# Weights fetched one layer ahead, constants behind the first norm, result stored by groups

**Profile.** One profiled execution on the slowest core, in us unless ns is written; L12 is line 12 of the kernel. 1 busy time (PEld: TensorE's weight loads), 2 busy tenths in 40 slices (PEclk: granted clock), 3 DMA queues, 4 the chain that ended last, 5 costly groups with the idle time before them and its releaser, 6 DMA issues. The chain is left out here.

```text
span 3569.1 us, 52991 instructions
## 1 busy us (share of the span) xinstructions
PE 2607.3 (73%) x20644; PEld 1545.1 (43%) x20644; DVE 2097.8 (59%) x4142; ACT 1361.3 (38%) x2355; POOL 580.0 (16%) x581
## 2 busy tenths in 40 slices
PE   3777769999969959986887997578878962444361
PEld 2444526666734424443443443445553540222250
DVE  4888824444458635545654543568772225999756
ACT  3555515555522212222323442257841321444321
POOL 1323410000000023323431000011113011000003
PEclk9888859999979979997988998779988985777665
DMA  2000000000000010000000002000010111000010
GB/s 79 1 2 1 2 6 7 4 4 7 1 1 1 1 62 2 1 2 13 11 5 1 1 1 79 12 10 10 8 29 27 28 39 30 1 1 1 19 53 24
DMA packets 40834, 51.89 MB, mean 15 GB/s; under 512 B 9163, under 2 KB 30740, under 8 KB 39444
## 3 DMA queue, kind: packets, MB, share of 16 engines
q1 hardware_dynamic: 38548, 44.39, 3.9%
q0 software_dynamic: 2048, 4.20, 0.4%
HBM read 39.39 MB, written 9.18 MB: 14 GB/s over the span
## 5 line engine op out<-in xcount | busy, mean ns | idle before, releaser
L121 POOL TENSOR_TENSOR l_rstd<-l_moments,w-1_minus_half 128x4 f32<-128x4 f32 x104 | 117.6, 1131 | 1671.4 <-DVE l_moments L115 1649.4
L1197 DVE TENSOR_REDUCE l_top<-l_p_score 128x4 f32<-128x1024 f32 x64 | 78.3, 1224 | 223.9 <-PE l_p_score L983 223.9
L1402 PE MATMUL l_p_gate<-l_h_t,w_wg 128*128 128x512 f32 x400 | 209.0, 605 | 0.0
L1425 PE MATMUL l_p_out<-l_hidden,w_wd 128*128 128x512 f32 x400 | 204.4, 594 | 3.0 <-DVE l_hidden L1695 2.9
L2886 DVE SCALAR_TENSOR_TENSOR l_mix<-l_decay,l_cb 128x1024 f32<-128x1024 f32 x128 | 169.2, 1336 | 44.5 <-ACT l_decay L2772 42.0
L800 DVE TENSOR_REDUCE l_top<-l_ring 128x8 f32<-128x1024 f32 x128 | 150.7, 1220 | 67.1 <-PE l_ring L616 66.8
L2772 ACT ACTIVATE l_decay<-l_p_ring 128x1024 f32<-128x1024 f32 x128 | 130.2, 1031 | 147.7 <-PE l_p_ring L2660 146.3
L334 ACT ACTIVATE l_probs<-l_probs,l_minus_top 128x128 f32<-128x128 f32 x512 | 156.8, 393 | 53.4 <-DVE l_minus_top L404 53.4
L1695 DVE TENSOR_TENSOR l_hidden<-l_act_out,l_p_spread 128x512 f32<-128x512 f32 x128 | 85.7, 685 | 128.9 <-ACT l_act_out L1523 128.7
L3137 PE MATMUL l_p_s<-w-1_ident,l_z 128*128 128x128 f32 x128 | 29.2, 423 | 179.6 <-ACT l_z L3176 179.6
L127 DVE TENSOR_SCALAR l_h<-x_res,l_moments,l_rstd 128x128 f32<-128x128 f32 (+1 forms) x384 | 112.4, 355 | 44.2 <-POOL l_rstd L121 43.9
(11 more groups left out here) (476 smaller groups left out, 6287.6 us busy)
## 6 DMA issues: line engine op xcount, KB each, us to landing
l_c_t<-in_ctx_t SPq DMA_DIRECT2D x24, 256.0 KB, 2.7
l_rows_in<-l_zero SPq DMA_DIRECT2D x1, 2432.0 KB
l_tile_h<-l_rows_in SPq DMA_DIRECT2D x38, 64.0 KB
l_rows_out<-l_tile_y SPq DMA_DIRECT2D x38, 64.0 KB, 1.5
x_res<-in_x SPq DMA_DIRECT2D x1, 2048.0 KB, 7.4
w_mask<-in_mask SPq DMA_DIRECT2D x1, 2048.0 KB, 9.2
w_wg<-in_l2f_wg SPq DMA_DIRECT2D x1, 2048.0 KB
w_wu<-in_l2f_wu SPq DMA_DIRECT2D x1, 2048.0 KB
```

Source lines behind the costliest of these rows:

```text
L121: return nc.gpsimd.tensor_tensor(rstd[:, :], moments[:, :, 1], minus_half[:, 0:moments.shape[1]], ALU.pow)
L1402: nc.tensor.matmul(p_gate[k % 2][:, :], w["wg"][:, s, :], h_t[:, g % 4, :], start=True, stop=True)\
L1425: nc.tensor.matmul(p_out[:, :], w["wd"][:, s, :], hidden[:, k % 4, :], start=(s == 0), stop=(gated and s == steps - 1)).then_inc(down, 1)
```

**Timings so far.**

- median of 3 runs: 3554.74 us (3553.4 to 3560.43)
- the profiled execution: its own time / its span: 3570.89 / 3569.1 us
- busy PE, DVE, ACT, POOL (share of the span): 73%, 59%, 38%, 16%
- starts of acts 1, 2, 3 (first load issued): 1262.28, 2205.57, 2967.99 us
- first transposes of layer 0 (PE, L2594): 33.88 us
- median from issue to landing, load of 256 KB (context block): 2.7 us
- the same, store of the 2,048 KB result: 7.1 us
- spacing of load issues in `load`: 0.47 us
- DMA rate in 2208 to 2232 us (act 2's loads): 285 GB/s

**Computes.**

```
x = x + L0_attn(norm(x))      # 0  state space (convolution, scan, gate)
x = x + L0_xattn(norm(x), c)  # 1  8 heads, own and context keys
x = x + L0_ffn(norm(x))       # 2  16 experts, gated, by groups
x = x + L1_attn(norm(x))      # 3  16 heads, causal, latent
x = x + L1_xattn(norm(x), c)  # 4  16 heads, key mask, biases
x = x + L1_ffn(norm(x))       # 5  8 experts, top 2
x = x + L2_attn(norm(x))      # 6  1 head
x = x + L2_xattn(norm(x), c)  # 7  16 heads, relative bias from a table
x = x + L2_ffn(norm(x))       # 8  7 routed experts and a shared one
x = x + L3_attn(norm(x))      # 9  16 heads, sparsemax over 32 patterns
x = x + L3_xattn(norm(x), c)  # 10 1 head, drop mask
x = x + L3_ffn(norm(x))       # 11 quantized product
```

**Patch.** Each layer gets its own loads. While layer p runs, SyncE issues the loads of layer p+1 (`at.fetch`), and the tensors of even and odd layers lie at opposite ends of the memory, weights and work buffers alike. Layer 0 starts on the first group of x; the other 28 blocks are loaded behind its weights. Some constants move behind the first norm; in layer 7 the table is part of the weights fetched during layer 6, and its four flips stand between the first transposes and projections. Layer 11 stores each group of the result as it is finished.

```diff
+FIRST_LOADS = 8
     def sbuf(self, name, shape, dtype=F32):
-        return self.ctx.enter_context(self.nc.sbuf_tensor(f"{self.name}_{name}", shape, dtype))
+        return self.ctx.enter_context(self.nc.sbuf_tensor(f"{self.name}_{name}", shape, dtype, side=self.side))
...
 # attention16_biased (layer 7)
                     sp.dma_start(c_t[:, :], ctx_t[:, j * GROUP * T:(j + 1) * GROUP * T]).then_inc(ctx_in, 16)
+                    if j == 0:
+                        at.fetch(sp)
...
+                flip(0)
                 turn_h(0)
+                flip(1)
                 queries(0)
+                flip(2)
                 keys(0)
+                flip(3)
                 value_rows(0)
                 pe.wait_ge(v_ready, 1)
+                pe.wait_ge(setup, 2)
...
                 norm_stats(0)
+                nc.vector.memset(ones_own[:, :, :], 0.0)
                 norm_apply(0)
+                nc.vector.memset(v_own[:, :, :], 0.0).then_inc(setup, 1)
+                dve.wait_ge(setup, 1)
+                for r in range(4):
+                    nc.vector.memset(ones_own[:, r, HD * r:HD * (r + 1)], 1.0)
+                for n in range(4):
+                    dve.wait_ge(flipped, n + 1)
+                    last = nc.vector.tensor_copy(bias[:, 4 * n:4 * n + 4, :], p_score[n // 2][:, n % 2, :, :])
+                last.then_inc(setup, 1)
+                dve.wait_ge(setup, 2)
                 dve.wait_ge(normed, 1)
+                copy_values(0)
                 norm_stats(1)
-                copy_values(0)
...
 # attention16_turned (layers 3 and 4): causal, mask and minus behind norm_stats(0), the clearing behind norm_apply(0)
                 norm_stats(0)
+                if causal:
+                    nc.vector.tensor_copy(causal_b[:, :], w["causal"][:, :])
+                    nc.vector.tensor_copy(ident_b[:, :], const["ident"][:, :])
...
+                nc.vector.memset(minus[:, :], -1.0).then_inc(setup, 1)
                 norm_apply(0)
+                nc.vector.memset(top[:, :, :, :], 0.0)
+                nc.vector.memset(ones_own[:, :, :], 0.0)
+                nc.vector.memset(v_own[:, :, :], 0.0).then_inc(setup, 1)
...
 # experts_routed (layer 8): the fetch stands first
             def _(sp):
+                at.fetch(sp)
                 sp.wait_ge(setup, 1)
...
 # state_space (layer 0): constants behind the first norm, only the padding columns cleared
-                nc.vector.memset(padded[:, :, :, :].rearrange("p c u t -> p (c u t)"), 0.0)
+                nc.vector.memset(padded[:, :, :, 0:TAPS - 1].rearrange("p c u t -> p (c u) t"), 0.0)
...
                     if (k := group_at(g, -17)) is not None:
                         norm_apply(k)
+                    if g == -16:
+                        constants()
...
 # sparse_attention (layer 9)
-                dve.wait_ge(loaded, w["n"])
+                layernorm_stats(nc, dve, order, x, 0, stats, moments, pad).then_inc(stats_ready, 1)
+                dve.wait_ge(at.loaded, at.count)
...
 # quantized (layer 11)
+            def _(sp):
+                for i in range(NG):
+                    sp.wait_ge(added, i + 1)
+                    at.store(sp, i)
+                at.store(sp, None)
...
 # build
+            def fetch(sp, p=p):
+                if p == 0:
+                    sp.dma_start(x[:, 0:GROUP, :], aps["x"][:, 0:GROUP, :]).then_inc(x_first, 16)
+                    for n, (t, src) in enumerate(jobs[0]):
+                        sp.dma_start(t, src).then_inc(w_first if n < FIRST_LOADS else loaded[0], 16)
+                    sp.dma_start(x[:, GROUP:, :], aps["x"][:, GROUP:, :]).then_inc(x_rest, 16)
+                for t, src in jobs.get(p + 1, ()):
+                    sp.dma_start(t, src).then_inc(loaded[p + 1], 16)
+
+            count = 16 * (len(jobs[p]) - (FIRST_LOADS if p == 0 else 0))
+            at = Place(sides[p % 2], loaded[p], count, fetch, store, x_first, x_rest, w_first)
+            LAYERS[p](nc, x, const, tiles[p], at, aps)
+            held[p].close()
```

More of the change, by code:

```diff
@@ L51, in sem, with __init__ @@
         return handle
+class Place:
+    def __init__(self, side, loaded, count, fetch, store, x_first, x_rest, w_first):
+        self.side, self.loaded, self.count, self.fetch, self.store = side, loaded, count, fetch, store
+        self.x_first, self.x_rest, self.w_first = x_first, x_rest, w_first
 class Order:
@@ L141, in attention16_biased @@
     with ExitStack() as ctx:
-        L = Layer(nc, ctx, name)
+        L = Layer(nc, ctx, name, at.side)
         stats = L.sbuf("stats", [T, GROUP, 6])
@@ L200, in _, with flip @@
                     sp.dma_start(c_t[:, :], ctx_t[:, j * GROUP * T:(j + 1) * GROUP * T]).then_inc(ctx_in, 16)
+                    if j == 0:
+                        at.fetch(sp)
             @block.tensor
             def _(pe):
[L204 to L209, removed]
+                pe.wait_ge(at.loaded, at.count)
+                def flip(n):
+                    nc.tensor.matmul(p_score[n // 2][:, n % 2, :, :], w["flip"][:, :],
+                                     w["rel"][:, 4 * n:4 * n + 4, :], start=True, stop=True).then_inc(flipped, 1)
                 def turn_h(j):
@@ L315, in _ @@
             def _(act):
-                act.wait_ge(loaded, w["n"])
-                act.wait_ge(setup, 2)
+                act.wait_ge(at.loaded, at.count)
                 def copy_h(j):
@@ L547, in attention16_turned @@
         with nc.Block() as block:
[L548 to L553, removed]
+            @block.sync
+            def _(sp):
+                if ctx_t is not None:
+                    sp.dma_start(c_t[:, :], ctx_t[:, 0:GROUP * T]).then_inc(ctx_in, 16)
+                at.fetch(sp)
+                if ctx_t is not None:
+                    for j in range(1, NG):
+                        sp.wait_ge(proj, 3 * j)
                         sp.dma_start(c_t[:, :], ctx_t[:, j * GROUP * T:(j + 1) * GROUP * T]).then_inc(ctx_in, 16)
@@ L697, in _ @@
             def _(act):
-                act.wait_ge(loaded, w["n"])
-                act.wait_ge(setup, 2)
+                act.wait_ge(at.loaded, at.count)
+                act.wait_ge(setup, 1)
                 def copy_prepared(j, step):
@@ L1346, in experts, with _ @@
         with nc.Block() as block:
+            @block.sync
+            def _(sp):
+                at.fetch(sp)
             @block.tensor
             def _(pe):
-                pe.wait_ge(loaded, w["n"])
+                pe.wait_ge(at.loaded, at.count)
                 pe.wait_ge(setup, 1)
@@ L1673, in _ @@
                 add_h(1)
-                for part in range(len(at["route"])):
+                for part in range(len(when["route"])):
                     route(0, part)
@@ L1717, in _ @@
                             add_h(2 * j + 3)
-                        for part, where in enumerate(at["route"]):
+                        for part, where in enumerate(when["route"]):
                             if s2 == where:
@@ L2165, in _, with attention1 @@
                         .then_inc(gathered[b * GATHERS // NB], 16)
-def attention1(nc, name, x, const, w, loaded, aps, cross):
+def attention1(nc, name, x, const, w, at, aps, cross):
     scale = 1.0 / 32.0 if cross else float(D) ** -0.5
     with ExitStack() as ctx:
-        L = Layer(nc, ctx, name)
+        L = Layer(nc, ctx, name, at.side)
         stats = L.sbuf("stats", [T, GROUP, 6])
@@ new lines, in _, with load_group, start, body @@
+            def _(sp):
+                def load_group(j, q):
+                    group, columns = bass.ts(j, GROUP), bass.ts(j, GROUP * T)
+                    if not isinstance(j, int) or j >= 2:
+                        sp.wait_ge(scored, j - 1)
+                    sp.dma_start(k_t[:, q, :], aps["ctx_t"][:, columns]).then_inc(k_in[q], 16)
+                    if not isinstance(j, int) or j >= 2:
+                        sp.wait_ge(masked, j - 1)
+                    sp.dma_start(drop[:, q, :, :], aps["drop"][:, group, :]).then_inc(drop_in[q], 16)
+                    if not isinstance(j, int) or j >= 2:
+                        sp.wait_ge(weighed, j - 1)
+                    sp.dma_start(v[:, q, :, :], aps["ctx"][:, group, :]).then_inc(v_in[q], 16)
+                def start():
+                    load_group(0, 0)
+                    at.fetch(sp)
+                def body(i, p, last_group):
+                    if not last_group:
+                        load_group(i + 1, 1 - p)
+                if cross:
+                    pipelined(sp, None, start, body)
+                else:
+                    at.fetch(sp)
@@ L2579, in state_space, with _ @@
         with nc.Block() as block:
+            @block.sync
+            def _(sp):
+                at.fetch(sp)
             @block.tensor
             def _(pe):
-                pe.wait_ge(loaded, w["n"])
-                pe.wait_ge(setup, 4)
+                pe.wait_ge(at.w_first, 16 * FIRST_LOADS)
                 def ring(slot):
```

(87 more changed lines are left out.)

292 lines of the change are left out of this document (120 added, 172 removed).

**After the run.** The edit saved 2.4% of the run time.

The kernel takes 3470.7 us (median of 4 runs, 3468.61 to 3473.17) against 3554.07 us before (4 runs, 3552.38 to 3560.43): ratio 0.9757, 95% interval 0.9742 to 0.9772, 2.4% faster. The profiled execution took 3472.24 us, its span 3470.1 us. The busy times hardly moved, PE 2606.9 us (2607.3 before) and DVE 2095.6 us (2097.8): what went is idle time.

The account below looks back on a forecast made before the run. The chain through the layers sets the end, so idle starts are paid in full. Terms 23 + 13 + 9 + 10.5 + 11 + 1 + 21 + 4.5 = 93 us off (2.6%) gave 3,462 us, range 3,448 to 3,484 in 8 cases of 10.

Parts of the forecast that it names:

- layers 0 to 2, start: Kernel start: first transposes behind only group 0 of x and eight loads, near 10.5 us instead of 33.9; 23 us off.
- layer 3, loads and constants: Layer 3's start: 14.5 us idle for loads, 13 removed; 5.7 us of constants ahead of the first norm hidden under projections.
- layer 4, constants: Layer 4's start: constants moved behind the norm lie under the projections; with layer 3's constants 11 us together.
- layer 6, loads: Layer 6's start: of 10.2 us idle for loads, fetching ahead removes 9 us.
- layer 7, table, bias, clearing: Layer 7's start: 18.1 us idle for table and flips, bias copy 2.5, clearing about 5; 24 us, net 21.
- layer 9, loads and norm: Layer 9's start: 11.85 us idle for loads, 10.5 removed; norm moved ahead of the constants, 1 us.
- store: Kernel end: 7.4 us after the store's issue become about 3 for the last group; 4.5 us off.
- three flips between its projections: Layer 7: three flips placed between the projections give back about 3 of the 24 us.
- the strongest way to the other side: Odd layers (about 1,950 us) 5% slower from tensor places or running transfers: loses 98 us, ends at 3,560 us; slower 0.02.
- The context block of layer 7 behind the 6 MB of layer 8 in the queue: Layer 7: second context block queues behind layer 8's 6 MB, some 22 us at 285 GB/s, against about 30 until needed.

**Why the prediction was nearly right.**

Forecast were 3,462 us, 93 us off; measured were 3470.7 us, 83 us off, with the forecast's sign and inside its range of 3,448 to 3,484 us. The main cause of the gain is the one forecast: layers no longer stand idle at their start, for loads or behind constants, and the kernel no longer waits for all of x and its weights. With the loads of layers 3, 6, 7 and 9 issued at their own start the kernel took 3497.07 us, 26.4 more; with the constants of layers 3, 4, 7 and 9 in front of the norm again 3483.86, 13.2 more; with layer 0's start and the single store put back 3487.09, 16.4 more. These three make 56 us, each sure to some 6 us only, by which the medians of the kernel before differ between the rounds of runs (3554.07, 3560.21 and 3555.62 us). The kernel before was slower at its starts than they are: layer 3, for instance, idled 14.5 us for weights that stood in the queue behind those of layer 5, where its own six loads cost 5.7 us. At the first norms this can be read off: of the 24.7 us that the change won at layer 0, the start put back costs 16.6; of layer 3's 19.2, its own loads and the constants cost 4.8 and 5.7; of layer 6's 9.1, its own loads cost 5.1. What is left over there is 21 of the other 27 us. That the parts add up in one kernel was not tried.

Point by point, by a second profile of the kernel before (span 3556.4 us) and the changed kernel's (3470.1 us), as the lead of the changed kernel at GpSimd's rstd rows (one such row, the reciprocal deviation of a norm, for each group of blocks):

| place | forecast, us | lead won, us |
|---|---|---|
| layers 0 to 2, start | 23 | 24.7 at the first norm, 21.0 at the last of layer 2 |
| layer 3, loads and constants | 13 + 5.7 | 19.2 |
| layer 4, constants | 5.3 | 6.1 at the first norm, 3.4 behind the layer |
| layer 6, loads | 9 | 9.1 at the first norm, 8.0 behind the layer |
| layer 7, table, bias, clearing | 24 - 3 | 23.8 at the first norm, 17.6 behind the layer |
| layer 8 | 0 | 2.9 |
| layer 9, loads and norm | 10.5 + 1 | 8.8 at its second norm, 9.0 behind the layer |
| store | 4.5 | 5.1 |
| sum | 93 | 86.3 |

At the first norms of layers 0 to 7 the sizes held to 1.7 us. Two terms, layer 7's (3.4 us short) and layer 9's (2.5), make up most of the 6.7 us that are missing between these profiles; layers 0 to 2 and layer 4 fell short by 2 us each, and layer 8, forecast at nothing, made good 2.9 by luck: it varies by as much between kernels that leave it alone.

The term that failed most is layer 7's. It was said to win 24 us at its start and to give back 3, for three flips between its projections. The 23.8 us came; 6.2 us were given back, and hardly to the flips: from the first transposes to the copied keys TensorE and ScalarE needed 7.7 us with the flips between, and 7.3 before, as the keys' product found the upper clock level behind the flips (1.02 us and not 2.07). That 3 of the 6.2 us had been allowed for, to another cause, was luck. GpSimd takes its work in program order here, and the second group's rstd stands in front of the spread of the keys. The change had put that group's statistics behind the copy of the values, so GpSimd spread the keys 4.5 us after they were ready, and TensorE waited 4.47 us for it. With the statistics moved back to where they do not hold GpSimd, the kernel took 3460.95 us, 9.7 less, with the flips where they were: the change as it is leaves that on the table. This line of the diff was in sight, and so was the row that GpSimd's spread began 0.1 us after the key copy before (start us, us, operation, [idle before]):

```profile
2344.37 0.58 ACT L329 COPY l_k_t<-l_p_misc 128x512 f32<-128x512 f32 x1 [2.16 <-PE l_p_misc L224]
...
2345.03 4.03 POOL L456 TENSOR_TENSOR l_spread<-l_k_t,w-1_slot_of 128x512 f32<-128x512 f32 x4 [4.91 <-ACT l_k_t L329]
...
2347.87 2.09 PE L248 MATMUL l_p_score<-l_spread,l_q_t 32*128 32x512 f32 x8 [0.78 <-DVE l_v_own L391]
```

At the first scores 3.0 of the 6.2 us are lost. The rest goes with the granted clock: it was up again 15 us after the first scores in the kernel before, and only after some 20 us with the change. The windows in which it rises, before (second profile) and then after (columns: PE, PEld, DVE, ACT, POOL busy, granted clock, DMA share, GB/s):

```profile
2360.80:2363.80 3.00, 3.00 (x56) 2.06 (x56) 2.06 (x2) 3.00 (x11) 0.00 (x0) 0.98 0.00 0
```

```profile
2288.40:2291.40 3.00, 3.00 (x12) 1.57 (x8) 1.50 (x2) 2.60 (x9) 0.00 (x0) 0.50 0.00 0
2291.40:2294.40 3.00, 3.00 (x67) 2.43 (x65) 0.94 (x1) 1.07 (x2) 0.00 (x0) 0.67 0.02 5
```

The first scores stand at 2345.86 us in the one and at 2273.45 in the other.

Layer 9's term failed by its handover: every layer was taken to start 1.3 us after the last addition of the layer in front, as layer 4 does, but layer 8's end takes 4.07 us. In the trace of before, the first load of act 3 is issued 3.5 us after layer 8's last addition, so this was to be seen too:

```profile
2963.32 1.14 DVE L2146 SCALAR_TENSOR_TENSOR x_res<-l_picked,l_weight,x_res 128x128 f32<-128x128 f32 x4 [3.85 <-DMA l_picked<-l_rows_out,l_source_u]
...
2967.99 0.33 SPq L3800 DMA_DIRECT2D w_key_t<-in_l3a_key  x1
```

Layer 4's 2.7 us, given back between its first norm and its end, are there against both profiles of the kernel before, and they go with the granted clock. One of its groups, before (second profile) and then after, in the same columns:

```profile
1710.56:1743.81 33.25, 28.46 (x404) 15.47 (x400) 20.77 (x42) 10.43 (x11) 13.15 (x13) 0.95 0.04 10
```

```profile
1664.77:1699.03 34.26, 29.80 (x404) 16.47 (x400) 20.77 (x42) 10.44 (x11) 13.16 (x13) 0.90 0.03 10
```

Three of its groups took 34.2 to 34.4 us at 0.90, where they had taken 33.0 to 33.5 at 0.95. Why the clock was lower there was not tried. The 4 us of layers 0 to 2 are not settled: layer 0 was up to 4.7 us shorter in other profiles with the same instructions in it, and against the first profile of the kernel before the lead loses nothing in layers 1 and 2, so differences of this size cannot be put down to the change.

That the fetches would disturb the compute, or tensors at the other end of the memory be read more slowly, which was the strongest way to the other side, did not happen: in layers 1, 3, 5 and 11, whose tensors are now at the other end, the lead holds to 0.2 us from the first group's norm to the last's. It seemed so in layer 9, where the first pair of profiles lost 6.2 us between its second norm and its end: its 128 output products took 6.7 us in the first group and not 5.3. But the kernel before, profiled a second time, took 48.2 us for its eight groups of them, as the changed kernel does (48.3), where its first profile has 36.9; and with TensorE kept busy by 20 transposes ahead of each group's they took 30.8 us in the changed kernel, at the same places in the memory. It is when the granted clock goes up from 1.2 to 2.4 GHz: in the first group, 3 us after the first of the products in one execution of the kernel before and 6 us in the other. The page "TensorE: Matmul & The Clock Gate" of the Trainium skill, section "What's actually happening", says that what opens the gate runs freely and does not start anew with a kernel, so that the same kernel meets it in another phase from run to run; the two profiles of one kernel agree, with 36.9 and 48.2 us. No run here shows what set the one pattern or the other.

The context block of layer 7 behind the 6 MB of layer 8 in the queue was no loss: TensorE had its second key product at 2297.40 us, with no wait for a DMA in front of it. On the loads themselves: the page "DMA: Bandwidth & Descriptors" of the Trainium skill, section "Anatomy of one DMA — SWDGE (gpsimd) path", fits about 2 us and the bytes at 436 GB/s to DMAs that GpSimd issues. Carried over to the loads here, which SyncE issues, that is an estimate of 2.6 us for 256 KB; the median in the trace of before is 2.7 us.

**What to carry to other kernels.**

Where layers run one after another, as here, an idle stretch at a layer's start that ends with a DMA can be booked as a gain of fetching ahead, less the barrier's own time, which is to be read at that very layer (0.9 us at most starts here, 4.07 behind layer 8). Constants moved behind a norm are not free because VectorE is idle there: look for the engine that takes its next work in program order behind a result of VectorE's that moves too. Before a loss of a few us in a layer that the change left alone is explained, profile the kernel before a second time.

**What the runs showed of the hardware.**

Two executions of one kernel differed by 11.3 us in the time of the same 1,024 products of layer 9 (36.9 and 48.2 us), by when the granted clock rose. With TensorE busy for 2.35 us with transposes ahead of each group's products, the clock was at its upper level during the products in all eight groups.

In the first profile of the kernel before, TensorE stood twice for over 5 us in layer 8, while GpSimd scattered rows by indirect DMA, and the layer was 15.7 us longer than in the second. Around these stands ScalarE waited four times before an activation, 24.7 us in all and up to 8.5 us at a time, for a releaser that the profile calls "remote" and does not name; the second profile has no such wait. What ScalarE waited for is open.
